# Channels-first input and context, gates joined with the last projection, and three products of high and low parts for the routed heads' projections

## The chip, the cores and the metric

The kernel runs on one NeuronCore of a Trainium2 chip. The core has TensorE (matmuls and transposes; PE in the profile, its weight loads PEld), VectorE (DVE), ScalarE (ACT), GpSimd (POOL) and SyncE (SP, which here only issues DMAs). Each has its own in-order queue of instructions, and they wait for each other by semaphores. The metric is the device time of one execution in microseconds, the median of several runs.

## What is computed

A post-norm decoder layer on 16 sequences (b) of 256 tokens and 256 channels. Cut to what matters:

```python
def local_attention(x):            # 16 heads of 64, rotary, window 128 and the window before it
    q, k, v = split(x @ W_qkv)     # 256 -> 3 * 1024
    sim = rope(q) @ rope(k).T; sim = where(mask, -max, sim)
    return (softmax(sim) @ v) @ W_out
def cross_attention(x, c):         # one head of 256
    q, k, v = x @ Wq + bq, c @ Wk + bk, c @ Wv + bv
    return softmax(q @ k.T / 16) @ v
def routed_heads(x):               # 16 heads of 16
    q, k, v = (heads(x @ W.T + b) for W, b in ((Wq, bq), (Wk, bk), (Wv, bv)))
    q = (q / norm(q) + query_embedding) * softplus(temperature)
    h = softmax(q @ k.T / 4) @ v
    gates = softmax(h @ Wr.T + br); sw = softmax(h @ Ws.T + bs)
    factor = 2 * (sw[0] * sum(sw) + sw[1] * 3 * sum(top3(gates)))
    return (h * factor) @ Wp.T + bp
x = layernorm(x + local_attention(x))
x = layernorm(x + cross_attention(x, ctx))
x = layernorm(x + routed_heads(x))
```

## The kernel before

A sequence is 256 tokens, held as two tiles of 128 rows (T = 2), and 256 channels as two blocks of 128 (KC = 2). Every sequence goes through the same steps, each a named piece of work, and a step has a part on each engine that takes part in it.

**The order.** `PLACES` gives each step a place in a batch, `LATER` shifts that place for one engine, and batch b adds 80 b. Each engine's program is the list of all steps of all 16 batches sorted by that number, so work of several batches lies interleaved. Nothing else sets the order. The steps write their results into a ring of seven PSUM banks in TensorE's order; `ring.take` makes TensorE wait until the bank's last use has been read (`bank_read` names the semaphore).

**The steps the change touches.**
- `xT`: x of a batch is loaded with tokens on partitions (`x_in`). TensorE transposes it by four 128x128 transposes against `ident` (L516), ScalarE copies the bank to `x_t_high` (type fp32r), VectorE makes `x_t_low` = bank - high (L873).
- `unit`: twelve of them per batch, the q, k and v projections of the local attention. Each is made of three products, `SPLIT_PRODUCTS`: high x high, high x low, low x high, all in fp32r (L555 for q and k, L565 for v). The low part of x times the low part of the weights is left out. `split` makes the high and low parts of the weights once, at the start, out of ten loaded chunks.
- `cT`: the same transposition for the context, `c_in` to `c_t`, copied by ScalarE. `xk` and `xv` project `c_t`.
- `x2T`, `fq`, `fk`, `fv`: x after the second layernorm is transposed into `x_t` (the tensor `x2_t`; the profile leaves numbers out of names) and projected by `by_row` (L524) or `by_column` (L532) in plain fp32. The code issues four matmuls for each; the profile has eight, since each fp32 matmul is carried out as two instructions. An fp32r matmul is one instruction.
- `hT`, `gate`, `ffn`: the routed heads' output is transposed into `h_t`. `gate` multiplies it with 17 gate columns (L524, `gate_ws`), `ffn` with the 256 columns of `fwp`. VectorE adds the gate bias and takes the maxima (`gate`), ScalarE takes the exponential (`gate_exp`), VectorE works out the factor (`factor`), and `sum3` reads the bank of `ffn`, multiplies by the factor and adds x (L1112), then normalizes.

The steps around it: `scores`, `mask`, `exp`, `norm`, `turn`, `values`, `y` are the local attention of two heads each (`pack` is its rearranging DMA), `m_scores`, `m_max`, `m_turn`, `m_again`, `m_exp`, `m_values`, `m_back` the routed heads' attention, `stack_q` and `stack_k` its rearranging DMAs.

## Time and profile before

| | |
|---|---|
| median of 3 runs | 1217.61 us (1215.93 to 1219.45) |
| the profiled execution's own time | 1217.06 us |
| its span in the trace | 1215.3 us |
| busy: PE, DVE, ACT, POOL | 1172.8, 856.3, 670.2, 574.3 us |
| matmul instructions | 9216 |
| matmul chain's share of the chain that ended last | 94% |

The span is what the trace shows between first and last instruction; 1.8 us of the execution's time lie around it. A group's busy time counts the time in which one of its instructions was running, and the running times of neighbouring matmuls overlap: so the pace of TensorE is read from the distance between starts, not from the duration of one matmul.

### The profile page before, as it was taken

What the parts mean: (1) busy time and instruction counts of PE and PEld (TensorE: products, weight loads), DVE (VectorE), ACT (ScalarE), POOL (GpSimd) and SP (SyncE); (2) the same over time, 40 slices, a digit from 0 to 9 for tenths busy, and PEclk for the clock granted to TensorE, in tenths of its full rate; (3) what the DMA queues carried; (4) which work ended last, traced back from release to release, by engine and by line L of the source; (5) the groups of instructions that cost most, each with busy time, mean ns of one, the idle gap of its engine ahead of it and who ended that gap; (6) DMA issues with size and microseconds to landing.
All of it is one profiled execution on the core that took longest, in us unless ns stands there. A gap on an engine that the chain in (4) does not pass through costs nothing.

```text
span 1215.3 us, 29022 instructions
## 1 busy us (share of the span) xinstructions
PE 1172.8 (97%) x9216; PEld 963.9 (79%) x9216; DVE 856.3 (70%) x2807; ACT 670.2 (55%) x2047; POOL 574.3 (47%) x921
## 2 busy tenths in 40 slices
PE   4999999999999999999999999999999999999876
PEld 4788888888888888888888888888888888887654
DVE  5565576676768677776876768677676867767876
ACT  3565455565555556555555555555555555656343
POOL 4544745444554544555364354534455454453330
PEclk9999999999999999999999999999999999999998
DMA  9222222312322222223322322321232232221221
GB/s 287 70 62 53 66 70 68 83 41 60 72 67 71 73 61 65 61 65 83 71 53 73 73 55 65 88 63 49 72 76 62 69 76 57 59 60 47 56 62 34
DMA packets 81304, 85.05 MB, mean 70 GB/s; under 512 B 12802, under 2 KB 68226, under 8 KB 81154
## 3 DMA queue, kind: packets, MB, share of 16 engines
q1 hardware_dynamic: 81156, 83.20, 27.2%
q8 instruction: 78, 1.28, 0.5%
q14 instruction: 70, 0.57, 0.2%
HBM read 19.96 MB, written 4.19 MB: 20 GB/s over the span
## 4 chain that ended last, share of the span: by engine, by line
PE 94%; DVE 2%; DMA 1%; issue 1%; POOL 1%; ACT 1%; SPq 0%; POOLq 0%; DVEq 0%; ACTq 0%
PE bank L555 15%; PE bank L524 10%; PE y_bank L609 10%; PE bank L565 8%; PE bank L584 7%; PE bank L532 7%; PE bank L595 5%; PE bank L705 5%; PE bank L576 5%; PE bank L516 3%; PE bank L574 3%; PE bank L676 3%; PE bank L693 3%; PE bank L635 3%; PE bank L597 2%; PE bank L652 2%
## 5 line engine op out<-in xcount | busy, mean ns | idle before, releaser
L486 POOL TENSOR_SCALAR probs<-probs,row_inv 128x128 f32<-128x128 f32 (+1 forms) x512 | 210.9, 430 | 389.9 <-DVE row_inv L958 387.4
L765 ACT ACTIVATE probs<-scores,neg_max 128x128 f32<-128x128 f32 (+1 forms) x512 | 226.8, 451 | 93.6 <-DVE neg_max L950 82.5
L966 DVE TENSOR_REDUCE m_max<-bank 128x2 f32<-128x512 f32 x256 | 162.2, 681 | 49.3 <-PE bank L676 49.1
L950 DVE CUSTOM_DVE_ANT_0 scores<-bank,mask_s 128x128 f32<-128x128 f32 (+1 forms) x512 | 151.3, 351 | 60.5 <-PE bank L576 60.0
L479 POOL TENSOR_TENSOR qk_rot<-qk_rot,rope_sin 128x512 f32<-128x512 f32 x128 | 164.4, 1290 | 44.7 <-DVE rope_sin L939 44.6
L825 ACT ACTIVATE m_probs<-bank 128x512 f32<-128x512 f32 x256 | 136.2, 598 | 76.5 <-PE bank L693 76.4
L938 DVE TENSOR_TENSOR qk_rot<-bank,rope_s 128x512 f32<-128x512 f32 x128 | 88.0, 688 | 87.6 <-PE bank L555 84.4
L502 POOL TENSOR_TENSOR q_inv<-q_ss,power 128x4 f32<-128x4 f32 x128 | 128.6, 1021 | 9.9 <-DVE q_ss L1058 9.9
L609 PE MATMUL y_bank<-wout_s,o_t 128*128 128x256 f32 x512 | 129.6, 386 | 0.0
L776 ACT ACTIVATE probs_t<-bank 128x384 f32<-128x384 f32 x256 | 107.8, 491 | 38.6 <-PE bank L584 38.6
L555 PE MATMUL bank<-x_t_high,wqkv_high 128*128 128x256 f32 x512 | 115.7, 308 | 9.0 <-DVE x_t_low L873 8.9
L609 PEld LDWEIGHTS y_bank<-wout_s,o_t 128*128 128x128 f32 x512 | 90.8, 190 | 17.0 <-issue 5.3
L555 PE MATMUL bank<-x_t_high,wqkv_low 128*128 128x256 f32 x512 | 103.0, 283 | 0.0
L584 PE MATMUL bank<-ident,probs 128*128 128x128 f32 x768 | 102.9, 274 | 0.0
L555 PE MATMUL bank<-x_t_low,wqkv_high 128*128 128x256 f32 x512 | 102.8, 282 | 0.0
L765 ACT ACTIVATION_READ_ACCUMULATOR probs<-scores,neg_max 128x1 f32 x512 | 100.0, 195 | 0.0
L555 PEld LDWEIGHTS bank<-x_t_high,wqkv_high 128*128 128x128 f32 x512 | 80.5, 191 | 17.2 <-DVE wqkv_low L892 9.3
L584 PEld LDWEIGHTS bank<-ident,probs 128*128 128x128 f32 x768 | 86.5, 140 | 7.1 <-issue 5.3
L782 ACT ACTIVATE o_t<-bank 128x256 f32<-128x256 f32 x128 | 46.8, 380 | 74.8 <-PE bank L597 74.8
L939 DVE TENSOR_TENSOR rope_sin<-bank,rope_s 128x512 f32<-128x512 f32 x128 | 86.9, 679 | 0.0
L595 PE MATMUL bank<-probs_t,v 128*64 128x256 f32 x512 | 80.3, 392 | 0.1
L555 PEld LDWEIGHTS bank<-x_t_high,wqkv_low 128*128 128x128 f32 x512 | 79.7, 191 | 0.0
(161 smaller groups left out, 2346.9 us busy)
## 6 DMA issues: line engine op xcount, KB each, us to landing
qk_t<-qk_rot SPq DMA_DIRECT2D x256, 128.0 KB, 2.5
fk_parts<-fk_high SPq DMA_DIRECT2D x128, 64.0 KB, 2.1
fq_parts<-fq_high SPq DMA_DIRECT2D x128, 64.0 KB, 2.1
x_in<-in_x SPq DMA_DIRECT2D x16, 256.0 KB, 2.8
c_in<-in_ctx_in SPq DMA_DIRECT2D x16, 256.0 KB, 3.0
z<-in_x SPq DMA_DIRECT2D x16, 256.0 KB, 2.9
fk_parts<-fk_low SPq DMA_DIRECT2D x64, 64.0 KB, 2.1
fq_parts<-fq_low SPq DMA_DIRECT2D x64, 64.0 KB, 2.1
```

The lines of the kernel that those rows point to most:

```text
L479: nc.gpsimd.tensor_tensor(tile, tile, rope_sin[n % 2][:, :], ALU.add).then_inc(rot_done, 1)
L486: ins = nc.gpsimd.tensor_scalar(tile, tile, row_inv[:, n % STAT_SLOTS, t:t + 1], 1.0, ALU.mult, ALU.mult)
L502: nc.gpsimd.tensor_tensor(q_inv[:, some], q_ss[:, some], power[:, some], ALU.pow)\
L524: ins = nc.tensor.matmul(bank[:, t * C:t * C + width], src_t[:, k, t * P:(t + 1) * P], w[:, k, 0:width], start=(k == 0), stop=(k == KC - 1))
L555: ins = nc.tensor.matmul(bank[:, half * N:(half + 1) * N], (wqkv_high, wqkv_low)[w][:, k, at:at + P], (x_t_high, x_t_low)[mine][:, k, :], ...
L584: ins = nc.tensor.transpose(bank[:, j * P:(j + 1) * P], probs[:, n % P_SLOTS, j * P:(j + 1) * P], ident[:, :])
L595: nc.tensor.matmul(out_rows[e][:, 0:N], v[e][:, 0, :], tiles[e][:, 0:N], start=True, stop=False)
L609: ins = nc.tensor.matmul(y_bank[:, t * C:(t + 1) * C], o_t[:, i % O_SLOTS, t * P:(t + 1) * P], wout_s[:, i, :], start=(i == 0 and t == 0), ...
L765: ins = nc.scalar.activation(probs[:, n % P_SLOTS, lo:hi], scores[:, n % S_SLOTS, lo:hi], ACT.Exp, bias=neg_max[:, at, t:t + 1], scale=-1. ...
L825: nc.scalar.activation(m_probs[:, n % MP_SLOTS, :], ring.bank("m_again", b, m)[:, :], ACT.Exp)\
L950: ins = nc.vector.tensor_tensor_reduce(out=scores[:, n % S_SLOTS, lo:hi], in0=ring.bank("scores", b, h)[:, lo:hi], in1=mask_s[:, lo:hi], s ...
L966: nc.vector.tensor_reduce(m_max[:, quad % 2, at:at + 2], both(ring.bank("m_scores", b, m)), AX.X, ALU.max, negate=True).then_inc(m_max_don ...
```

## The change

- x and the context are given to the kernel with channels on partitions as well (`x_cols`, `ctx_cols`, arranged on the host). `x_in` and `c_t` are loaded in that form. `xT` has no part on TensorE: ScalarE copies `x_in` to `x_t_high`, VectorE subtracts. `cT` is only a DMA.
- `fq`, `fk`, `fv` become three fp32r products each, as the units are. Their weights are split at the start as chunks 10 to 12, through `x2_kept` as a waiting place; `x2T` writes a high part (ScalarE) and a low part (VectorE).
- `gate` and `ffn` become one matmul of 273 columns, one bank per token tile. ScalarE copies the 256 columns to `out_s`, `sum3` reads them from there; the gate columns are read by VectorE from the two banks. The copies wait for the gate sum.
- The loads at the start are put in another order (the identity later), and `PLACES` and `LATER` have new numbers throughout.

```diff
 PLACES = {
...
-    "unit": (-43.56, -38.23, -34.14, -26.8, -17.36, -3.68, -3.14, 6.91, 17.95, 19.04, 26.06, 27.68),
+    "unit": (-30.25, -28.25, -17.92, -10.83, -7.05, -5.45, 3.74, 4.84, 24.38, 26.74, 30.1, 33.76),
...
-    "scores": (0, 1.79, 15.22, 29.67, 33.2, 52.3, 59.31, 64.54),
+    "scores": (0, 16.73, 29.42, 40.45, 40.94, 55.47, 60.29, 79.07),
...
-                         "gate": (gate_sum_done, 1), "ffn": (ffn_read, 1)}
+                         "ffn": (ffn_read, T)}
...
                     if name == "xT" and b + 1 < B:
-                        sp.wait_ge(*ring.is_ready("xT", b, 0))
-                        sp.dma_start(x_in[:, :, :], rows(x, b + 1)).then_inc(x_loaded, 16)
+                        sp.wait_ge(x_low_done, b + 1)
+                        sp.dma_start(x_in[:, :, :], columns(x_cols, b + 1)).then_inc(x_loaded, 16)
                     elif name == "cT" and b + 1 < B:
-                        sp.wait_ge(*ring.is_ready("cT", b, 0))
-                        sp.dma_start(c_in[:, :, :], rows(ctx_in, b + 1)).then_inc(c_loaded, 16)
+                        sp.wait_ge(*ring.is_ready("xv", b, 0))
+                        sp.dma_start(c_t[:, :, :], columns(ctx_cols, b + 1)).then_inc(c_loaded, 16)
...
+                def by_row_split(step, src, w):
+                    bank = ring.take(pe, *step)
+                    for t in range(T):
+                        for j, (mine, part) in enumerate(SPLIT_PRODUCTS):
+                            for k in range(KC):
+                                ins = nc.tensor.matmul(bank[:, t * C:(t + 1) * C], src[mine][:, k, t * P:(t + 1) * P],
+                                                       w[part][:, k, :], start=(j == 0 and k == 0),
+                                                       stop=(j == 2 and k == KC - 1))
+                    ins.then_inc(ring.filled(*step), 1)
...
                     elif name == "fq":
-                        pe.wait_ge(x2_t_done, b + 1)
-                        by_row(step, x2_t, square["fwq"], C)
+                        if b == 0:
+                            pe.wait_ge(split_low, N_CHUNKS)
+                        pe.wait_ge(x2_high_done, b + 1)
+                        pe.wait_ge(x2_low_done, b + 1)
+                        by_row_split(step, (x2_t_high, x2_t_low), (fw_high[0], fw_low[0]))
                     elif name == "fk":
-                        by_column(step, x2_t, square["fwk"])
+                        by_column_split(step, (x2_t_high, x2_t_low), (fw_high[1], fw_low[1]))
...
-                    elif name == "gate":
+                    elif name == "ffn":
                         pe.wait_ge(h_t_done, b + 1)
-                        by_row(step, h_t, gate_ws, NG)
-                    elif name == "ffn":
-                        by_row(step, h_t, square["fwp"], C)
+                        bank = ring.take(pe, *step)
+                        for k in range(KC):
+                            ins = nc.tensor.matmul(bank[:, 0:C + NG], h_t[:, k, i * P:(i + 1) * P], wp_gate[:, k, :],
+                                                   start=(k == 0), stop=(k == KC - 1))
+                        ins.then_inc(ring.filled(*step), 1)
...
+                    elif name == "ffn":
+                        act.wait_ge(*ring.is_ready(*step))
+                        act.wait_ge(gate_sum_done, b + 1)
+                        if b:
+                            act.wait_ge(out_stored, b * 16)
+                        nc.scalar.activation(out_s[:, i, :], ring.bank(*step)[:, 0:C], ACT.Copy).then_inc(ffn_read, 1)
...
                     if name == "xT":
-                        low_part(x_t_low, step, x_t_high, x_high_done, x_low_done)
+                        dve.wait_ge(x_high_done, b + 1)
+                        nc.vector.tensor_tensor(x_t_low[:, :, :], x_in[:, :, :], x_t_high[:, :, :].bitcast(F32),
+                                                ALU.subtract).then_inc(x_low_done, 1)
...
-                        for t in range(T):
-                            ins = nc.vector.scalar_tensor_tensor(z[:, 2, t, :], ring.bank("ffn", b, 0)[:, t * C:(t + 1) * C],
-                                                                 gsmall[:, 11, t:t + 1], x2_kept[:, b % X2_SLOTS, t, :],
-                                                                 ALU.mult, ALU.add)
+                        for t in range(T):
+                            ins = mark(nc.vector.scalar_tensor_tensor(z[:, 2, t, :], z[:, 2, t, :], gsmall[:, 11, t:t + 1],
+                                                                      x2_kept[:, b % X2_SLOTS, t, :], ALU.mult, ALU.add))
```

How the new numbers move instructions is seen in the three places below; rows of each engine's program in its order, x4 meaning four alike.

TensorE in the middle of the run, before, around the gate and the transposition of x for the next batch (L524 the gate columns, L565 a v unit, L516 the transposes, L555 a q or k unit, L584 `turn`):

```order
L524 MATMUL bank<-gate_ws,h_t 128x17 x4
L565 MATMUL bank<-wqkv_high,x_t_high 128x512 x2
L565 MATMUL bank<-wqkv_low,x_t_high 128x512 x2
L565 MATMUL bank<-wqkv_high,x_t_low 128x512 x2
L516 MATMUL bank<-ident,x_in 128x128 x4
L555 MATMUL bank<-x_t_high,wqkv_high 128x256 x2
```

The same engine after the change, around the joined matmul (L759; L599 a v unit, L620 `turn`, L749 `m_back`, L589 a q or k unit):

```order
L599 MATMUL bank<-wqkv_high,x_t_high 128x512 x2
L599 MATMUL bank<-wqkv_low,x_t_high 128x512 x2
L599 MATMUL bank<-wqkv_high,x_t_low 128x512 x2
L759 MATMUL bank<-wp_gate,h_t 128x273 x4
L620 MATMUL bank<-ident,probs 128x128 x6
L749 MATMUL bank<-ident,h_sums 128x128 x2
L589 MATMUL bank<-x_t_high,wqkv_high 128x256 x2
```

The matmuls of 17 columns and the transposes of x have gone from TensorE's program, and between them and the next unit stands nothing in their place.

TensorE after the change, from the transposition of x after the second layernorm (L535 with `x_kept`) to the first product of `fq` (L552; L645 is `y`, L729 `m_again`, L712 `m_scores`):

```order
L535 MATMUL bank<-ident,x_kept 128x128 x4
L620 MATMUL bank<-ident,probs 128x128 x6
L589 MATMUL bank<-x_t_high,wqkv_high 128x256 x2
L589 MATMUL bank<-x_t_high,wqkv_low 128x256 x2
L589 MATMUL bank<-x_t_low,wqkv_high 128x256 x2
L589 MATMUL bank<-x_t_high,wqkv_high 128x256 x2
L589 MATMUL bank<-x_t_high,wqkv_low 128x256 x2
L589 MATMUL bank<-x_t_low,wqkv_high 128x256 x2
L645 MATMUL y_bank<-wout_s,o_t 128x256 x2
L729 MATMUL bank<-fq_parts,fk_parts 128x256 x4
L712 MATMUL bank<-fk_parts,fq_parts 128x256 x4
```

Before, one unit and two `turn` steps stood there; now one unit, one `turn`, one `y` and several steps of the routed heads' attention.

ScalarE after the change, around the two new copies (L877, to the tile `z` as `out_s`; L860 is `m_exp`, L767 copies of whole banks, L815 the copies of `turn`, L804 `exp`):

```order
L860 ACTIVATE m_probs<-bank 128x512 x2
L767 ACTIVATE v<-bank 128x512
L877 ACTIVATE z<-bank 128x256 x2
L815 ACTIVATE probs_t<-bank 128x384 x2
L767 ACTIVATE x_t<-bank 128x512
L804 ACTIVATE probs,row_sum<-scores,neg_max 128x128
```

The copies, which wait for VectorE's gate sum, now stand ahead of the copies of `turn`, of the transposed x1 and of the next exponentials.

## Rows read from the trace of the kernel before

**Rows 1.** Page: busy time of each engine, and granted clock by slice.

```profile
PE 1172.8 (97%) x9216; PEld 963.9 (79%) x9216; DVE 856.3 (70%) x2807; ACT 670.2 (55%) x2047; POOL 574.3 (47%) x921
...
PEclk9999999999999999999999999999999999999998
```

**Rows 2.** Windows: busy us (instructions) of each engine in four stretches.

```profile
core 0: us, PE busy (x) PEld busy (x) DVE busy (x) ACT busy (x) POOL busy (x), PEclk, DMA share, GB/s
0.00:60.00 60.00, 41.29 (x283) 35.42 (x284) 32.10 (x85) 25.99 (x74) 28.40 (x39) 0.94 0.62 181
...
300.00:600.00 300.00, 300.00 (x2403) 248.99 (x2401) 219.48 (x723) 169.85 (x525) 147.53 (x238) 1.00 0.28 68
600.00:900.00 300.00, 300.00 (x2407) 248.19 (x2407) 220.06 (x732) 172.53 (x535) 147.21 (x239) 1.00 0.27 67
...
1140.00:1215.00 75.00, 53.32 (x420) 36.54 (x420) 55.17 (x169) 26.12 (x55) 15.00 (x22) 0.88 0.18 49
```

**Rows 3.** Groups on TensorE by shape: count, busy us, mean ns, idle before.

```profile
L524 PE MATMUL bank<-fwq_s,x_t 128*128 128x256 f32 x128 | 30.4, 380 | 0.7 <-ACT x_t L729 0.7
...
L524 PE MATMUL bank<-gate_ws,h_t 128*128 128x17 f32 x128 | 17.6, 270 | 1.0 <-ACT h_t L729 1.0
```

**Rows 4.** Groups on ScalarE and VectorE by shape, same columns.

```profile
L782 ACT ACTIVATE o_t<-bank 128x256 f32<-128x256 f32 x128 | 46.8, 380 | 74.8 <-PE bank L597 74.8
...
L729 ACT ACTIVATE c_t<-bank 128x512 f32<-128x512 f32 x16 | 9.2, 574 | 0.0
...
L873 DVE TENSOR_TENSOR x_t_low<-bank,x_t_high 128x512 fp32r<-128x512 f32 x16 | 10.9, 680 | 0.0
```

**Rows 5.** Timeline of TensorE, 640 to 645: start us, us, what, count.

```profile
640.38 1.07 PE L524 MATMUL bank<-gate_ws,h_t 128*128 128x17 f32 x8
641.29 0.70 PE L565 MATMUL bank<-wqkv_high,x_t_high 128*128 128x512 f32 x2
...
642.76 0.60 PE L516 MATMUL bank<-ident,x_in 128*128 128x128 f32 x4
643.11 0.48 PE L555 MATMUL bank<-x_t_high,wqkv_high 128*128 128x256 f32 x2
643.43 0.40 PE L555 MATMUL bank<-x_t_high,wqkv_low 128*128 128x256 f32 x2
643.67 0.40 PE L555 MATMUL bank<-x_t_low,wqkv_high 128*128 128x256 f32 x2
643.91 0.40 PE L555 MATMUL bank<-x_t_high,wqkv_high 128*128 128x256 f32 x2
...
644.62 0.82 PE L584 MATMUL bank<-ident,probs 128*128 128x128 f32 x6
```

**Rows 6.** Timeline of TensorE, 1095 to 1098.

```profile
1095.24 0.66 PE L516 MATMUL bank<-ident,c_in 128*128 128x128 f32 x4
1095.73 1.89 PE L524 MATMUL bank<-fwv_s,x_t 128*128 128x256 f32 x8
1097.46 0.60 PE L643 MATMUL bank<-ident,cross_p 128*128 128x128 f32 x4
```

**Rows 7.** Timeline of all engines, 13 to 33.

```profile
13.72 0.77 PE L555 MATMUL bank<-x_t_high,wqkv_high 128*128 128x256 f32 x2 [8.88 <-DVE x_t_low L873]
...
18.11 1.66 POOL L479 TENSOR_TENSOR qk_rot<-qk_rot,rope_sin 128x512 f32<-128x512 f32 x1 [11.16 <-DVE rope_sin L939]
...
18.54 1.77 DVE L892 TENSOR_TENSOR wqkv_low<-x_t,wqkv_high 128x512 fp32r<-128x512 f32 x1
...
32.20 0.80 PE L574 MATMUL bank<-qk_t 64*128 64x128 f32 x4 [6.10 <-DMA qk_t<-qk_rot]
```

**Rows 8.** Timeline of all engines, 1202 to 1209.

```profile
1202.81 1.57 PE L524 MATMUL bank<-gate_ws,h_t 128*128 128x17 f32 x8 [0.75 <-ACT h_t L729]
...
1204.23 3.76 PE L524 MATMUL bank<-fwp_s,h_t 128*128 128x256 f32 x8
...
1208.08 0.87 DVE L1112 SCALAR_TENSOR_TENSOR z<-bank,gsmall,x_kept 128x256 f32<-128x256 f32 x2 [0.62 <-PE bank L524]
```

More of the change, by code:

```diff
@@ L100 @@
[L100 to L112 removed]
+    "cT": (-98.88,),
@@ new lines @@
+    "m_turn": (229.18, 241.61, 253.86, 275.45),
+    "m_exp": (240.76, 243.13, 253.11, 259.95, 275.83, 287.97, 301.29, 312.74),
+    "m_again": (248.06, 251, 263.62, 267.72, 283.39, 295.25, 304.21, 317.18),
+    "m_values": (256.27, 285.43, 301.56, 320.68),
+    "m_back": (262.6, 304.7, 313.7, 320.81),
+    "v_copy": (310.99,),
+    "hT": (339.76,),
+    "ffn": (351.8, 351.92),
+    "gate": (362.8,),
+    "factor": (365.84,),
+    "sum3": (383.75,),
+    "gate_exp": (434.16,),
+    "norm3": (438.49,),
@@ new lines @@
+    "vector": {"cT": -30.78, "cross_turn": 0.01, "cross_values": -42.41, "exp": -7.36, "factor": 0.07, "ffn": 2.3,
+               "fk": -0.33, "fqT": 16.53, "fv": -0.62, "gate": -10.46, "gate_exp": -15.04, "m_again": 11.95,
+               "m_back": 11.81, "m_exp": -20.09, "m_scores": 4.12, "m_values": -2.37, "mask": -4.06, "norm": 3.56,
+               "norm1": 45.19, "norm2": -4.08, "norm3": -21.08, "pack": 18.37, "power": -34.85, "scaled": -8.65,
+               "scores": -11.18, "soft": 2.72, "squares": 4.33, "stack_k": 0.03, "stack_q": -12.32, "sum3": -11.53,
+               "turn": -10.04, "unit": 1.12, "v_copy": 1.3, "values": 5.37, "x2T": 1.54, "xk": 11.49, "xq": 6.49,
+               "xv": -2.38, "y": -2.88, "z1": -45.79, "z2": -23.1},
@@ new lines @@
+    "gpsimd": {"cT": 0.05, "cross_norm": -2.38, "cross_scores": 0.32, "cross_values": 9.38, "fk": 18.34,
+               "fq": -27.79, "fqT": 3.34, "fv": 41.29, "gate": 12.51, "gate_exp": 10.07, "hT": 25.78, "m_back": 14,
+               "m_exp": -58.16, "m_scores": -0.69, "m_turn": -34.96, "m_values": 0.48, "mask": -65.95,
+               "norm1": -1.47, "norm3": 0.41, "pack": 8.67, "power": -2.92, "scores": -8.02, "split": -0.32,
+               "squares": -4.35, "stack_k": 44.24, "stack_q": -24.13, "sum3": -2.5, "turn": 51.19,
+               "v_copy": -70.23, "values": 0.69, "x2T": -51.85, "xT": 1.36, "xk": -1.79, "xv": -0.12, "z1": -47.18,
+               "z2": -18.98},
@@ L526, in by_row, with by_column_split @@
                     ins.then_inc(ring.filled(*step), 1)
+                def by_row_split(step, src, w):
[7 more added lines that the diff above has]
+                    ins.then_inc(ring.filled(*step), 1)
+                def by_column_split(step, src, w):
+                    bank = ring.take(pe, *step)
+                    for a in range(KC):
+                        for j, (mine, part) in enumerate(SPLIT_PRODUCTS):
+                            for k in range(KC):
+                                ins = nc.tensor.matmul(bank[:, a * N:(a + 1) * N], w[part][:, k, a * P:(a + 1) * P],
+                                                       src[mine][:, k, :], start=(j == 0 and k == 0),
+                                                       stop=(j == 2 and k == KC - 1))
+                    ins.then_inc(ring.filled(*step), 1)
                 def by_column(step, src_t, w):
@@ L806, in _ @@
                             act.wait_ge(*ring.is_ready("fv", b - 1, 0))
-                        copy(flat(x2_t), step, x2_t_done)
+                        copy(flat(x2_t_high), step, x2_high_done)
                     elif name == "fk":
```

247 lines of the change are left out of this document (113 added, 134 removed).

## The prediction

> **What bounds the kernel now.** I read the page's busy times first: TensorE is busy 97% of the span, VectorE 70%, ScalarE 55%, GpSimd 47%, at full granted clock nearly throughout [rows 1]. The windows say where the missing 3% lies: between 300 and 900 us TensorE is busy in every microsecond, 300.00 of 300.00 twice, at clock 1.00 [rows 2]. In the first 60 us it misses 18.7 us and in the last 75 us 21.7 us. So the middle of the run costs exactly what TensorE's program costs, and an instruction taken out of it shortens the run by its pace there. Pace has to be read from distances between starts. The unit at 643.11 shows why: two fp32r matmuls take 0.40 us by their row, yet the next pair starts 0.24 us later (643.43, 643.67, 643.91) [rows 5]. The group sums count that overlap (30.4 us for 128 instructions of fq is 0.237 each, the pace below is 0.216) and give me only counts [rows 3].
>
> **The change part by part.** All prices are per batch, in TensorE time, at full clock.
>
> *Transposes of x and of the context, removed.* The four of x begin at 642.76 and the next step at 643.11: 0.35 us [rows 5]. The four of the context begin at 1095.24 and the next step at 1095.73: 0.49 us [rows 6]. Together 0.84. Their copies move: x_t_high still takes one ScalarE copy, now out of SBUF, and c_t's copy of 574 ns goes [rows 4]. The loads wait for a reader of the previous batch and have most of a batch's length to land; I cost them at nothing. If the load of c_t came late, `xk` would wait for it, with everything behind it on TensorE.
>
> *Gate columns joined.* `gate` begins at 640.38, the next step at 641.29: 0.91 us for eight instructions of 17 columns each [rows 5]. They go. The last projection grows from 256 to 273 columns. No row shows that width. Its cost lies between nothing and the whole old 0.91; nearest is the fp32 projection of 256 columns, 1.73 us (1095.73 to 1097.46) [rows 6], and in proportion to columns 17/256 of it are 0.115. I take 0.12, since eight long matmuls show no fixed part that would grow. Gain 0.79.
>
> *Three products instead of fp32.* A projection of 256 x 256 costs 1.73 us now, eight instructions [rows 6]. The new one is twelve fp32r instructions of 256 columns, the very shape of a q or k unit, which runs from 643.11 to 644.62: 1.51 us with its entry, and 12 x 0.118 = 1.42 without [rows 5]. Gain 0.22 to 0.31 each; I take 0.22, as each follows other kinds of work. Three projections: 0.66. That is the part of which most is expected by type and least comes: one fp32r instruction costs 0.118 us, but 1.73/8 = 0.216 per fp32 instruction is less than twice that, and there are twelve against eight. The Trainium skill ("FP8 and Floating Point Precision", TensorE Precision Notes) says that true fp32 takes four passes through the array. By the page three passes of four would be 1.30 us and the run would end near 1175; the 1.51 of the trace gives 1185.
>
> Sum: 0.84 + 0.79 + 0.66 = 2.29 us per batch, 36.6 in 16. Two of these do not count: the first transposition of x, done while TensorE waited 8.88 us for x_t_low [rows 7], 0.35; and the last gate, which I cost with the tail, 0.79. That leaves 35.5.
>
> *Other engines.* VectorE gains the low part of x2, one more operation of the kind that takes 680 ns [rows 4], 0.68 per batch; ScalarE gains two copies of 256 columns at 380 ns and loses one of 574 [rows 4], net 0.19. With VectorE at 70% over 76 us a batch, both fit. The dependency grows too: `fq` now waits for copy and low part in turn. In the new order one `turn`, one whole unit (1.51), one `y` and three steps of the heads' attention stand between, and the unit alone outlasts the 574 ns of a copy and the 680 of a low part [rows 4]. Without that cover it would cost 0.68 a batch, 11 in all.
>
> *Start.* The first unit waits for x_t_low, which in both programs stands behind the same weight splits, so 13.72 stays. Then TensorE waits 6.10 us for the first rearranged q and k, until 32.20 [rows 7]; that DMA stands behind the load issues on SyncE, as many as before. By the diff seven units stood before the first `scores` (places up to -3.14, against 0), and now six do. One unit of 1.5 us moves behind the wait: +1.5. The weight splits added for the routed heads lie behind the others on ScalarE and VectorE and are hidden by that wait.
>
> *End.* Now the last gate starts at 1202.81 and is done at 1204.38; its VectorE chain runs beside `ffn` and is over before 1208.08 less the 0.62 of idle, at 1207.46, 3.08 us later. `sum3` starts at 1208.08: 5.27 from the start of `gate` [rows 8]. After, the joined matmul takes 3.76 x 273/256 = 4.01 (the mean granted clock is 0.88 in that window [rows 2], and 3.76 stands for what takes 1.89 at full clock [rows 6]), then the 3.08 come in line: 7.09. That is +1.8. The two copies lie beside the chain.
>
> 1217.06 - 35.5 + 1.5 + 1.8 = **1184.9**, so **1185**. The profiled execution took 1217.06 us, 0.5 under the median of 1217.61, so the forecast needs no shift to stand for a median. A change under 0.3%, 3.6 us, could not be told from none here.
>
> **The rivals.**
>
> *A: the joined matmul's copies hold up ScalarE.* The two new copies wait for the gate sum, an operation of VectorE that stands in its queue behind masks and layernorms. ScalarE takes its queue in order, and behind the copies wait the copies of `turn`, the x1 copy and the exponentials, and for these TensorE. For it: TensorE has no idle time at all in the middle, so every new wait shows. Against it: all other engines have 30% of slack or more. If ScalarE waits 1.5 us a batch and TensorE half of it or the whole, 12 to 24 come back: 1197 to 1209, I say 1200.
>
> *B: slower than before.* VectorE's subtraction of x_t_low now has both operands in SBUF. At 18.54 such an operation took 1.77 us, over GpSimd's operation that began at 18.11 and ran 1.66 (until 19.77), where the one from the bank takes 680 ns [rows 4, 7]. So it can be held up by 1.1 us, and GpSimd by it. All twelve units of the next batch wait for x_t_low. TensorE would have to lose more than 32/16 = 2.0 us a batch for a slowdown, about two such holds in line each time, x_t_low and then the rotations or normalizations on GpSimd that it pushed back; at 2.5 us a batch the time is 1225. Against it: the step is placed long before its units. The Trainium skill ("SBUF — State Buffer", section "SBUF: two separate sides") describes an exclusive lock of a port pair that VectorE, with two operands from SBUF, and GpSimd share. By that rule, the trace agrees: 1.77 is what is left of GpSimd's operation plus one free run.
>
> *C: each product costs a quarter of fp32.* If fp32's 1.73 is four equal parts and three of them remain, the split projection takes 1.30: 0.21 more per projection than I take, 10 us in 48, and 1175. For it: next to fp32 neighbours a step often starts earlier by its row than its share. Against it: 1.51 and 1.42 in the rows of the same shape. The four passes of the skill's page, named above, are this rival.
>
> *D: the split brings nothing.* If weights or moving data of the new tiles run at the cold pace of entry each time (0.32 for the first pair against 0.24 [rows 5]) in each of the three products, twelve instructions cost 1.42 + 6 x 0.08 = 1.9, and 0.17 are lost instead of 0.22 won: 1185 + 48 x 0.39 = 1204. Gate and transposes alone remain.
>
> **How the numbers follow.** My forecast, 1179 to 1192, gets 0.64. A gets 0.14, C 0.11, D 0.06, B 0.04, and 0.01 is for a wash near 1217. The range of 1175 to 1204 takes in the forecast, C down to its middle, A up to most of its span, and D; it leaves out B and the outer parts of A and C, under 2 in 10. Only B is slower and only the wash the same: faster 0.95, same 0.01, slower 0.04.
>
> **What would show it.** In windows of the middle TensorE should stay at 300.00 busy; the distance of equal steps of two batches should fall by 2.3 us. The split projection should take 1.5 us from its start to the next step's, the joined matmul 1.8 to 1.85. If A is right, the middle windows miss some us, with TensorE released by ScalarE's `probs_t` or `m_probs`; if B, the released-by column names x_t_low or `probs` of GpSimd, and x_t_low's mean is over 1 us. The first `scores` should still begin near 32, after a wait of about 7.6, and the last `sum3` 7 us after the last h_t. The forecast is wrong if the new order, which I can only judge step by step, leaves gaps that no step above names, or if the end, where waits of VectorE's and GpSimd's chains follow each other, grows by more than the 1.8.

## The result, and the profile after

The changed kernel takes **1181.57 us** (1179.43 to 1182.83), beside 1218.53 (1215.93 to 1220.58) for the kernel before on the same chip: a ratio of 0.970, 95% interval 0.967 to 0.972. The forecast was 1185. The profiled execution took 1181.08 us with a span of 1179.3; before it was 1217.06 and 1215.3, so 36.0 us are to be accounted for. Two executions further below, one of the run with the low part first and one of the last run, took about twice and three times as long as the others of their kernel and are left out of the medians.

The page of the changed kernel, the busy times and the granted clock by slice, and the windows:

```profile
PE 1129.1 (96%) x9152; PEld 935.2 (79%) x9152; DVE 887.0 (75%) x2842; ACT 673.9 (57%) x2066; POOL 587.8 (50%) x921
...
PEclk9899999999999999999999999999999999999988
```

```profile
0.00:60.00 60.00, 38.13 (x261) 32.82 (x262) 31.53 (x88) 27.30 (x78) 28.79 (x39) 0.91 0.62 184
...
300.00:600.00 300.00, 299.92 (x2478) 249.96 (x2475) 235.80 (x757) 176.03 (x547) 154.31 (x246) 1.00 0.27 69
600.00:900.00 300.00, 300.00 (x2464) 250.10 (x2463) 236.87 (x753) 178.08 (x549) 160.56 (x247) 1.00 0.28 71
...
1100.00:1179.00 79.00, 51.49 (x440) 34.47 (x438) 57.73 (x178) 30.80 (x68) 14.78 (x22) 0.89 0.18 50
```

Against [rows 1, 2]: TensorE has lost 43.7 us of work and still has no idle time in the middle; VectorE went up by 31 us and ScalarE by 4, where nobody waits for it. But the first 60 us hold less TensorE work than before (38.13 against 41.29), and at the end 27.5 of 79 us are idle, where it was 21.7 of 75: work that was taken out of the two edges is only in part time won. Over the whole span 43.7 us of work went and 7.7 us of idle time came.

TensorE's timeline around the changed steps, each as start, duration, line, tiles and count. The joined matmul, with the `turn` that follows it in every batch of the middle:

```profile
342.43 2.01 PE L759 MATMUL bank<-wp_gate,h_t 128*128 128x273 f32 x8
344.28 0.82 PE L620 MATMUL bank<-ident,probs 128*128 128x128 f32 x6
```

the last projection of the kernel before, followed by a v unit (before):

```profile
372.23 1.89 PE L524 MATMUL bank<-fwp_s,h_t 128*128 128x256 f32 x8
373.77 0.81 PE L565 MATMUL bank<-wqkv_high,x_t_high 128*128 128x512 f32 x2
```

and two split projections near the end, fv and fq:

```profile
1099.37 0.59 PE L552 MATMUL bank<-fwv_high,x_t_high 128*128 128x256 f32 x2
...
1100.98 1.89 PE L543 MATMUL bank<-xwv_s,c_t 128*128 128x256 f32 x8
...
1116.25 0.48 PE L552 MATMUL bank<-fwq_high,x_t_high 128*128 128x256 f32 x2
...
1117.75 0.27 PE L719 MATMUL bank<-ident,m_max 128*8 128x128 f32 x1
```

From start to the next step's start: 1.85 us for the joined matmul, 1.54 for the old last projection, 1.61 and 1.50 for the two split ones. Adding up such distances over eight batches of the middle gives this table (us per batch):

| step | before | after |
|---|---|---|
| fq, fk, fv | 1.73, 1.73, 1.73 | 1.49, 1.59, 1.42 |
| gate and last projection | 0.91 + 1.54 | 1.85 |
| transposes of x and context | 0.35 + 0.44 | 0 |
| twelve units | 18.50 | 18.16 |
| scores | 4.80 | 5.30 |
| all the rest | 40.32 | 39.70 |
| whole batch | 72.05 | 69.51 |

A marker for the edges is `xq`, one step that each batch has once: the first of them starts at 92.99 us before and 92.22 after, the distances between the sixteen starts sum to 1037.1 and 1001.9, and 85.2 us follow the last one in both kernels. So 0.8 + 35.2 + 0.0 = 36.0. That doesn't make the edges free. Sixteen batches at the middle's gain of 2.54 would be 40.6 us; 36.0 came, so the edges took 4.6 back. Where they did is told with the start and the end below.

### The profile page after: what moved, and what is told of

Same layout as the page of the kernel before. It is cut to its first block, busy times and chain, and to the rows that moved or that the text cites. A ratio compares the mean times of both kernels' runs of the same rounds, so it can differ in the third digit from the quotient of the medians.

```text
span 1179.3 us, 28939 instructions
## 1 busy us (share of the span) xinstructions
PE 1129.1 (96%) x9152; PEld 935.2 (79%) x9152; DVE 887.0 (75%) x2842; ACT 673.9 (57%) x2066; POOL 587.8 (50%) x921
## 4 chain that ended last, share of the span: by engine, by line
PE 92%; SPq 3%; DVE 2%; issue 1%; POOL 1%; DMA 1%; ACT 1%; POOLq 0%; DVEq 0%; ACTq 0%
PE bank L589 15%; PE y_bank L645 9%; PE bank L599 8%; PE bank L620 7%; PE bank L631 6%; PE bank L741 5%; PE bank L610 5%; PE bank L571 5%; PE bank L552 4%; PE bank L608 4%; PE bank L729 3%; PE bank L712 3%; PE bank L535 3%; PE bank L759 2%; PE bank L633 2%; PE bank L685 2%
## 5 line engine op out<-in xcount | busy, mean ns | idle before, releaser
L498 POOL TENSOR_TENSOR qk_rot<-qk_rot,rope_sin 128x512 f32<-128x512 f32 x128 | 175.3, 1370 | 233.5 <-DVE rope_sin L980 233.4
L804 ACT ACTIVATE probs<-scores,neg_max 128x128 f32<-128x128 f32 (+1 forms) x512 | 226.1, 447 | 39.3 <-DVE neg_max L991 37.2
L860 ACT ACTIVATE m_probs<-bank 128x512 f32<-128x512 f32 x256 | 136.6, 595 | 55.0 <-PE bank L729 51.1
L815 ACT ACTIVATE probs_t<-bank 128x384 f32<-128x384 f32 x256 | 110.8, 487 | 63.9 <-PE bank L620 63.9
L589 PE MATMUL bank<-x_t_high,wqkv_high 128*128 128x256 f32 x512 | 113.9, 304 | 13.2 <-DVE x_t_low L930 13.2
L645 PE MATMUL y_bank<-wout_s,o_t 128*128 128x256 f32 x512 | 126.4, 379 | 0.0
L620 PE MATMUL bank<-ident,probs 128*128 128x128 f32 x768 | 104.7, 272 | 0.0
L589 PE MATMUL bank<-x_t_high,wqkv_low 128*128 128x256 f32 x512 | 103.7, 284 | 0.0
L589 PE MATMUL bank<-x_t_low,wqkv_high 128*128 128x256 f32 x512 | 103.6, 284 | 0.0
L645 PEld LDWEIGHTS y_bank<-wout_s,o_t 128*128 128x128 f32 x512 | 93.2, 190 | 12.4 <-issue 0.4
L804 ACT ACTIVATION_READ_ACCUMULATOR probs<-scores,neg_max 128x1 f32 x512 | 98.2, 192 | 0.0
L589 PEld LDWEIGHTS bank<-x_t_high,wqkv_high 128*128 128x128 f32 x512 | 82.2, 193 | 18.5 <-DVE wqkv_low L935 13.2
L620 PEld LDWEIGHTS bank<-ident,probs 128*128 128x128 f32 x768 | 89.1, 141 | 5.8
L767 ACT ACTIVATE v<-bank 128x512 f32<-128x512 f32 x64 | 38.2, 596 | 94.3 <-PE bank L599 94.3
```

The lines of the kernel that those rows point to most:

```text
L498: nc.gpsimd.tensor_tensor(tile, tile, rope_sin[n % 2][:, :], ALU.add).then_inc(rot_done, 1)
L589: ins = nc.tensor.matmul(bank[:, half * N:(half + 1) * N], (wqkv_high, wqkv_low)[w][:, k, at:at + P], (x_t_high, x_t_low)[mine][:, k, :], ...
L620: ins = nc.tensor.transpose(bank[:, j * P:(j + 1) * P], probs[:, n % P_SLOTS, j * P:(j + 1) * P], ident[:, :])
L645: ins = nc.tensor.matmul(y_bank[:, t * C:(t + 1) * C], o_t[:, i % O_SLOTS, t * P:(t + 1) * P], wout_s[:, i, :], start=(i == 0 and t == 0), ...
L804: ins = nc.scalar.activation(probs[:, n % P_SLOTS, lo:hi], scores[:, n % S_SLOTS, lo:hi], ACT.Exp, bias=neg_max[:, at, t:t + 1], scale=-1. ...
L815: nc.scalar.activation(probs_t[:, n % PT_SLOTS, :], ring.bank("turn", b, h)[:, 0:3 * P], ACT.Copy).then_inc(turned_done, 1)
```

## The experiments

Each run was timed beside the kernel before on the same chip; ratios are to that kernel. A batch is what the table above measures. The pace of the changed kernel to compare with is 69.5 us, its median 1181.6.

**The three projections in fp32 again**, everything else as changed.

```diff
-by_row_split(step, (x2_t_high, x2_t_low), (fw_high[0], fw_low[0]))
+by_row(step, x2_t_high, fw_high[0], C)
```

> The changed kernel (1181.6 us, two equal steps of neighbouring batches to be compared) with fq, fk, fv in plain fp32 again: one copy of x2, no low parts, no second subtraction on VectorE; places unchanged. If a split projection costs 1.51 us against 1.73 (my step), each batch gets 0.66 longer and the run ends near 1192. If it costs 1.30 (rival C), 1.29 per batch and about 1202. If it brought nothing (rival D), 1182 or less. A middle window stays at full TensorE busy time in all cases.

Measured: 1195.46 us, ratio 0.981 (0.980 to 0.983), 13.9 over the changed kernel; the batch 70.38, 0.87 longer. The steps themselves went from 4.50 to 5.06 us, +0.56; the other 0.3 lie in the steps around them, y and the units above all. In this kernel's timeline one fp32 projection and its follower:

```profile
326.76 1.97 PE L542 MATMUL bank<-fwq_high,x_t_high 128*128 128x256 f32 x8
328.56 0.27 PE L717 MATMUL bank<-ident,m_max 128*8 128x128 f32 x1
```

1.80 us, against 1.50 for the split one at the same place. The split is worth 13.9 us here, more than the 10.6 of the sum because of those neighbours, and neither nothing (rival D) nor the 20 of rival C. What it is worth is less than the type suggests: twelve instructions at 0.118 against eight at 0.216.

**Only the product of the high parts** (the other two products of fq, fk and fv are left out).

```diff
-for j, (mine, part) in enumerate(SPLIT_PRODUCTS):
+for j, (mine, part) in enumerate(SPLIT_PRODUCTS[:1]):
```

> The changed kernel with only the first of the three products in fq, fk, fv (high x high); the two with low parts are left out of the computation, their low parts are still made. Removes 24 fp32r matmuls a batch: at 0.118 to 0.126 us each 2.8 to 3.0 per batch, 45 to 48 in all, 1134 to 1137, if TensorE is still all that bounds. Rival: with TensorE at 66.8 us a batch the others no longer keep up everywhere (VectorE would be at 78%): TensorE gets idle time in the middle windows and a third or more of the 46 does not come.

Measured: 1155.2 us, ratio 0.948 (0.946 to 0.950): 26.4 less, not 46. The steps did shrink as reckoned, 4.50 to 1.97, 2.53 us a batch, but the batch only by 1.57. Timeline, then the window of the middle, then TensorE's waits (engine and line waited for, us in total, times, longest):

```profile
316.52 0.71 PE L552 MATMUL bank<-fwq_high,x_t_high 128*128 128x256 f32 x4
317.37 0.27 PE L719 MATMUL bank<-ident,m_max 128*8 128x128 f32 x1
```

```profile
300.00:600.00 300.00, 297.20 (x2432) 243.16 (x2431) 241.06 (x772) 182.76 (x568) 163.40 (x253) 1.00 0.28 72
```

```profile
PE bank L729 <- DVE fv L1091: 2.7, 11, 0.5
PE bank L712 <- DVE xv L1037: 2.4, 11, 0.4
```

Now VectorE's reading of the seven banks is late by up to half a microsecond in two places of most batches, and the scores take 0.6 longer. Covers that were ample at 69.5 us a batch are used up near 68. A forecast of pace from TensorE's instructions alone held here for the change itself, about 2.5 us a batch, and not for another 2.5 on top of it.

**The 17 gate columns as matmuls of their own**, into the same bank.

```diff
-ins = nc.tensor.matmul(bank[:, 0:C + NG], h_t[...], wp_gate[:, k, :], ...)
+nc.tensor.matmul(bank[:, 0:C], h_t[...], wp_gate[:, k, 0:C], ...)
+ins = nc.tensor.matmul(bank[:, C:C + NG], h_t[...], wp_gate[:, k, C:C + NG], ...)
```

> The changed kernel with the joined matmul cut in two again in the same bank: per tile, 256 columns and then 17 columns by matmuls of their own, all else unchanged. My step says 0.91 for the gate's matmuls less 0.12 for the width: 0.79 per batch, 12.6 in all, 1194. Rival: the short matmuls were cheap and the gain came from the new order around them: under 0.3 per batch, 1186 or less.

Measured: 1189.6 us, ratio 0.976 (0.975 to 0.978), 8.0 over the changed kernel; the profiled span is 9.4 longer. The batch is 70.23, +0.72, and the step 1.85 to 2.54, +0.69. Its timeline:

```profile
341.74 1.03 PE L759 MATMUL bank<-wp_gate,h_t 128*128 128x256 f32 x4
342.60 0.52 PE L762 MATMUL bank<-wp_gate,h_t 128*128 128x17 f32 x4
342.97 1.11 PE L759 MATMUL bank<-wp_gate,h_t 128*128 128x256 f32 x4
```

Four instructions of 17 columns take 0.37 us, 0.09 each, where 17 of 273 columns would be 6% of a long one. Why the total is 3 us under sixteen times 0.72, 11.5, is half seen: the distances between the sixteen `xq` add 9.3, the end adds 1.5, and the start was 1.3 us earlier in this run. Its work is the same there; TensorE began 0.64 us earlier (12.54, not 13.18), for which I have no cause. The first `xq` lies at 90.4 in the run with fp32 projections too, so single executions differ by 1 to 2 us at the start, and a difference of that size there proves nothing.

**x transposed on TensorE again**, with the order of the changed kernel (TensorE's and the copies' places for `xT` are those of its tables). x is loaded by tokens again, and the identity is loaded as second, as before.

```diff
+if name == "xT":
+    pe.wait_ge(x_loaded, (b + 1) * 16)
+    transposed(step, x_in)
-nc.scalar.activation(flat(x_t_high), flat(x_in), ACT.Copy)
+copy(flat(x_t_high), step, x_high_done)
```

> The changed kernel with x loaded by tokens, transposed by TensorE and read from a bank, as before; context and all else unchanged, the place of the step too. My step says 0.35 per batch in 15 batches: 5.3, 1187. It also gives the subtraction its operand from the bank: if VectorE's two operands in SBUF cost it time (rival B's first half), the mean of x_t_low falls from its present value to 680 ns here and GpSimd's L498 operation gets shorter. Rival: one more user of the ring of banks makes waits, over 10 us.

Measured: 1203.4 us, ratio 0.987 (0.985 to 0.989): 21.8 more than the changed kernel, four times what was expected; the batch is 71.09. The transposes are 0.53 of it, scores went from 5.30 to 6.47. TensorE and ScalarE in one batch:

```profile
568.72 0.60 PE L534 MATMUL bank<-ident,x_in 128*128 128x128 f32 x4
569.25 0.49 PE L612 MATMUL bank<-qk_t 64*128 64x128 f32 x4
...
570.84 0.49 PE L612 MATMUL bank<-qk_t 64*128 64x128 f32 x4 [0.67 <-issue]
```

```profile
569.41 0.60 ACT L769 ACTIVATE x_t_high<-bank 128x512 fp32r<-128x512 f32 x1 [2.26 <-PE bank L534]
569.91 0.83 ACT L774 ACTIVATE xk_t<-bank,xbk_c 128x256 f32<-128x256 f32 x2
```

ScalarE stood 2.26 us waiting for the transposes, and behind that waited the copy of xk_t. Whose bank the second scores wanted, the profile doesn't name (`issue`); the copy of xk_t ended at 570.74 and they began at 570.84, which fits. Two runs follow this up.

**The same, with ScalarE's copy of x behind the copies of xk_t and of one probs_t.**

```diff
-"xT": -3.59
+"xT": -1.2
```

> The kernel with x transposed on TensorE (1203.4 us), with one difference: on ScalarE the copy of x_t_high stands behind the copies of xk_t and one of probs_t in place of ahead of them. Theory: the 0.67 us that TensorE's second scores waited in each batch (its bank is that of xk, whose copy was queued behind x_t_high, which waited 2.26 us for the transposes) goes, and with it 14 x 0.67 = 9.4 us or a little more; what is left over the changed kernel is the transposes' own 0.35 to 0.53 a batch, 6 to 9 us: 1188 to 1194. Rival: another wait takes its place, since ScalarE still waits for the transposes somewhere, and the time stays at 1198 to 1204.

Measured: 1201.63 us, ratio 0.986 (0.984 to 0.987), the batch again 71.09. The rival holds. The scores are back at 5.30, the wait there is gone, and as much (1.17 us a batch) appears between the steps behind them (VectorE, then TensorE):

```profile
569.89 0.69 DVE L915 TENSOR_TENSOR x_t_low<-bank,x_t_high 128x512 fp32r<-128x512 f32 x1
```

```profile
570.73 1.07 PE L743 MATMUL bank<-m_probs,v_wide 128*32 128x256 f32 x16 [1.09 <-DVE x_t_low L915]
```

The products with the values of the routed heads take the bank of the transposes, and VectorE reads that bank last, behind four masks.

**The same, with VectorE's low part ahead of xq_t and of the masks as well.**

```diff
+"vector": {"xT": -2.0, ...}
```

> As the run with x transposed on TensorE and the ScalarE copy behind xk_t (1201.6 us), with one more difference: VectorE takes the low part of x, the last reader of the transposes' bank, ahead of xq_t and of the eight masks, not behind the first four masks. In that run the wait of 0.67 us at scores was gone, and a new one of 1.09 us stood at the products with the values of the routed heads, released by x_t_low at 570.49: 13.0 us in 12 turns. Theory: the transposes' own price is small (0.53 us a batch), and the rest of the 20 us is the time that their bank stays full; with both readers early the 1.09 goes and the time falls by 13 to 17: 1185 to 1191. Rival: the masks, now some 1.3 us later, or xq_t, make TensorE wait in turn, and the time stays at 1197 or over: then transposes on TensorE cost 20 us in this order wherever their readers stand.

Measured: 1260.89 us, ratio 1.035 (1.033 to 1.037); the batch is 75.3. The rival holds again, and dearly. VectorE's wait for x_t_high now blocks xq_t, whose bank the scores take:

```profile
DVE x_t_low L915 <- ACT x_t_high L769: 63.2, 17, 4.6
```

```profile
601.42 0.49 PE L612 MATMUL bank<-qk_t 64*128 64x128 f32 x4 [3.54 <-DVE xq_t L1041]
```

So a transposition on TensorE costs its 0.5 us and a bank of the ring, held until two other engines in line have read it. Wherever I put the readers, something queued behind one of them held a bank too. That no place exists is not shown: the order of before carried the same step for 0.35 us and without a wait [rows 5]. The 20 us are thus the price of putting the step back into an order made without it, not what it cost before.

**The order of before with the work of the changed kernel**, twice: the new or moved steps (`gate` in `ffn`, the two copies, the load of the context, the last three weight splits) put into the old tables by hand. In the second, only the load of the context stands elsewhere on SyncE:

```diff
-"sync": {"cT": 123.0,
+"sync": {"cT": 49.5,
```

> The changed kernel's work under the numbers of the kernel before: its PLACES and LATER, with new numbers only for what is new or must move (the three further splits, the joined matmul's two tiles, the gate sum, exponential, factor and sum3 behind it, the low part of x2 on VectorE, the load of c_t on SyncE). If what leaves TensorE's program is all that counts, as in my sum, a batch takes 69.5 to 70 us here too and the run ends within 1% of 1181.6, at 1180 to 1193. Rival: the new order is part of the gain, and under the old one TensorE waits somewhere in each batch: over 71 us a batch and over 1200.

> The changed kernel's work in the order tables of before, as in the run with 1406 us, but with the load of the next context placed right behind this batch's xv on SyncE, 73 us earlier than in that run. In that run TensorE waited 81.3 us in 15 turns at xk for c_t, and the clock fell to 0.94. Theory 1: that late load was the cause of nearly all of it, and the other waits (29.8 us for rope_sin, 12.7 for m_max) were drawn behind it. Then the order of before carries the new work nearly as well as the new order, and the 0.46 us a batch that the sum did not foresee are what the new order is worth: 1181.6 + 16 x 0.46 = 1189, anything from 1182 to 1196. Theory 2: the old order with the new steps put in by hand has waits of its own, on masks and rotations: TensorE still misses over 1 us a batch in the middle windows, and the time is over 1200.

Measured: 1406.15 us, ratio 1.154 (1.153 to 1.156), then 1286.39, ratio 1.056 (1.054 to 1.057). In the first the context came late in every batch, which is the case of the prediction's sentence on the load of c_t:

```profile
632.68 3.78 PE L569 MATMUL bank<-c_t,xwk_s 128*128 128x256 f32 x8 [5.60 <-DMA c_t<-in_ctx_cols]
```

xk ran at half pace behind the wait, 3.57 us where it is 1.73 elsewhere, and xv took 2.75: each wait was paid again in clock (0.94 over the middle). With the load 73.5 places earlier (a batch has 80) these 120 us are gone, and theory 2 stands for the rest: TensorE misses 18 us in 300, at clock 0.97, above all by waits on rotations and maxima.

```profile
300.00:600.00 300.00, 281.90 (x2244) 232.09 (x2244) 210.55 (x689) 159.25 (x495) 139.65 (x219) 0.97 0.26 63
```

```profile
PE bank L606 <- DVE rope_sin L978: 29.8, 11, 2.7
PE bank L717 <- DVE m_max L1005: 13.3, 16, 2.7
```

These runs can't price the new order, since the places that I put in by hand may be the fault. They do price the work among the old neighbours: fq, fk, fv take 1.49, 1.60, 1.42, the same as in the new order, but the joined matmul takes 1.65, with a v unit behind it as the old last projection had:

```profile
374.02 2.01 PE L757 MATMUL bank<-wp_gate,h_t 128*128 128x273 f32 x8
375.67 0.83 PE L597 MATMUL bank<-wqkv_high,x_t_high 128*128 128x512 f32 x2
```

So 17 more columns cost 0.11 (1.54 to 1.65), and the join is worth 0.91 + 1.54 - 1.65 = 0.80, close to the predicted 0.79. In the new order a `turn` follows and not a unit, and the distance is 1.85.

**The start.** The last four runs concern SyncE's loads. First, the fifteen loads that nobody needs before the cross attention, behind the first pack of q and k, in the changed kernel:

```diff
+if b == 0 and i == 0:
+    late_loads()      # xwq, xwk, xwv, wp_gate twice, nine rows and columns, ones
```

> The changed kernel with the 15 loads of weights and biases that nothing needs before the first y (cross-attention weights, joined last projection, rows, columns, the ones) issued behind the first pack of q and k on SyncE, not ahead of it. If SyncE's queue of issues is what holds the first scores until 32.9, they begin near 27 (four issues and 3.8 us to landing after GpSimd's second rotation), TensorE's wait of 8.7 shrinks by about 5, and the run ends near 1176. Rival: the second pack and the following ones now come behind the 15 loads, 7 us of issues, and the wait only moves to the next scores: within 2 us of 1181.6.

Measured: 1177.12 us, ratio 0.967 (0.966 to 0.969), 4.5 under the changed kernel. The first scores start 8.1 us earlier, at 24.79 and not 32.88, but the first that need the second pack then wait. TensorE:

```profile
24.79 0.49 PE L611 MATMUL bank<-qk_t 64*128 64x128 f32 x4 [2.02 <-DMA qk_t<-qk_rot]
...
36.95 0.80 PE L611 MATMUL bank<-qk_t 64*128 64x128 f32 x4 [2.80 <-DMA qk_t<-qk_rot]
```

and SyncE's queue, where the reason shows, 0.51 us from load to load and the second pack right behind the last:

```profile
22.98 0.60 SPq L409 DMA_DIRECT2D xwq_s<-in_xwq  x1
...
30.67 5.36 SPq L448 DMA_DIRECT2D qk_t<-qk_rot  x8
```

All fifteen behind the second pack:

> As the run with the late loads behind the first pack of q and k (1177.1 us), but behind the second pack. There the second pair of scores waited 2.80 us for its rearranged q and k at 36.95 us, behind thirteen loads that had been put between the packs. Theory: these 2.8 us go and TensorE does not fall to the lower clock there: 1174, at least under 1176. Rival: the second pack is limited by the rotations on GpSimd and not by the loads, and the time stays at 1177, or the loads, later now, keep the third pack, and it stays too.

Measured: 1180.71 us, ratio 0.969 (0.968 to 0.970), not to be told from the changed kernel. The wait of 2.80 went and one of 4.64 came, at 45.26 us, for the third pack: the loads are as long wherever they stand in one piece.

The same edit (behind the first pack) in the kernel before:

> The kernel before, with nothing changed but the loads of the later weights, put behind the first pack of q and k on SyncE. There TensorE waited 6.10 us for the first rearranged q and k, until 32.20 us. Theory: the wait belongs to the queue of load issues and not to the change, and 4 to 5 us are gained here as in the changed kernel (1177.1 against 1181.6): 1213 to 1215. Rival: in the kernel before, whose first q and k are ready later, the wait is limited by the rotations, and the time stays within 2 us of 1218.

Measured: 1224.0 us, ratio 1.005 (1.004 to 1.006): slower by half a per cent, against both theories. The first scores come 5.2 us earlier (27.05), and then the eighteen loads, 11 us of SyncE, keep the second pack:

```profile
41.62 0.80 PE L577 MATMUL bank<-qk_t 64*128 64x128 f32 x4 [11.37 <-DMA qk_t<-qk_rot]
```

Five loads behind each of the first three packs, in the changed kernel:

```diff
-if b == 0 and i == 0:
-    late_loads()
+if b == 0 and i < 3:
+    late_loads(i)
```

> The late loads of the changed kernel in three parts of five, behind the first, second and third pack of q and k. SyncE needs 0.51 us to issue one load (22.98 to 30.67 us for the fifteen behind the first pack), and in that run (1177.1 us) the second pack's scores waited 2.80 us for them; with all fifteen behind the second pack (1180.7) the third pack's waited 4.64. Theory: five in a row are 2.5 us of SyncE and fit between two packs, so both waits go: 1172 to 1175. Rival: the packs follow each other closer than SyncE has time for five loads, or TensorE then waits for something else at the start, and the time is that of the run with all behind the first pack, 1176 to 1179.

Measured: **1173.71 us**, ratio 0.964 (0.962 to 0.966), 7.9 under the changed kernel, the fastest version here that computes the whole result (one product alone is faster and leaves two out). Of the waits at scores only the first is left, and the first 60 us hold 44.80 us of TensorE's work instead of 38.13:

```profile
25.19 0.49 PE L614 MATMUL bank<-qk_t 64*128 64x128 f32 x4 [2.02 <-DMA qk_t<-qk_rot]
```

```profile
0.00:60.00 60.00, 44.80 (x315) 38.56 (x316) 34.23 (x100) 31.07 (x89) 31.83 (x44) 0.97 0.67 190
```

## Why the prediction was right, and where it was off

**What bounds the kernel: right for the middle.** The middle windows stay full and its pace gave 40.6 us, where the sum had 36.6. The edges took 4.6 back, where the forecast had 4.4 (0.35 and 0.79 that do not count, 1.5 and 1.8). So 36.0 came for a forecast of 32.2. Both halves are near, but their parts are not, and part of the closeness is luck: what the named steps gave is 2.08 a batch and not 2.29, 3.4 us too little, and 7.4 us came from steps that the sum did not name.

**Projections: right.** 0.69 a batch by the table, 0.56 when the split alone is undone (0.87 with its neighbours), 0.66 predicted. The 1.51 of a unit was the right row; the trace has 1.42 to 1.59. The Trainium skill ("FP8 and Floating Point Precision", TensorE Precision Notes) counts four passes for fp32; three products of four would be 1.30 us, an estimate from that page and the 1.73. The trace doesn't bear the 1.30 out: the leanest took 1.42. The four passes themselves are not refuted: four matmuls of four passes in 1.73 us are 0.108 a pass, but an fp32r instruction took 0.118, and each step has its entry on top. Rivals C and D are out.

**Transposes: right in size, half the story.** 0.79 against 0.84. What the sum did not hold is the bank: putting those of x back into this order costs 21.8 us, where their own time is 8.5 (0.53 a batch).

**Gate: too high in this order.** 0.60 against 0.79. The joined matmul took the 1.85 that the prediction names, and the width cost 0.11 where it said 0.12. The step that failed is the price of the old last projection: 1.73 was carried over from a projection that another kind of step follows, while `fwp` itself, with a v unit behind it, took 1.54. So 0.31 were added (1.54 to 1.85) and not 0.12, and of these 0.31 the width is 0.11 and the new follower, a `turn`, 0.20.

**The rest: not foreseen, 0.46 a batch in our favour.** It is spread over entries into steps: by the table the units gave 0.34 and the rest 0.62 (the product with cross_pt 0.28, y 0.12, xq and xk_t,xq_t 0.10 each, the others less), and the scores lost 0.50. The largest is a change of follower, the routed heads' products before and a v unit after (first pair before, second pair after):

```profile
315.86 1.89 PE L652 MATMUL bank<-xv,cross_pt 128*128 128x256 f32 x8
317.68 0.74 PE L693 MATMUL bank<-fq_parts,fk_parts 64*128 64x256 f32 x8
...
308.38 1.89 PE L685 MATMUL bank<-xv,cross_pt 128*128 128x256 f32 x8
309.92 0.82 PE L599 MATMUL bank<-wqkv_high,x_t_high 128*128 128x512 f32 x2
```

In the old order with the new work the product xk_t,xq_t takes 1.64 and xq 1.82, as before, and not the 1.54 and 1.73 of the new order. That it belongs to the order is likely; no run here gives the order's worth by itself.

**Start: the +1.5 came, and larger.** These are the rows of the changed kernel:

```profile
24.10 1.64 POOL L498 TENSOR_TENSOR qk_rot<-qk_rot,rope_sin 128x512 f32<-128x512 f32 x1 [2.44 <-DVE rope_sin L980]
24.54 1.76 DVE L935 TENSOR_TENSOR wqkv_low<-xk_t,wqkv_high 128x512 fp32r<-128x512 f32 x1
...
32.88 0.80 PE L608 MATMUL bank<-qk_t 64*128 64x128 f32 x4 [8.68 <-DMA qk_t<-qk_rot]
```

The first scores came 0.7 late and after a wait of 8.68 us (foreseen: near 32, 7.6), and TensorE's idle time in the first 60 us grew from 18.7 to 21.9. The first `xq` starts 0.8 early all the same, since 3.9 us less work stands ahead of it: the transposes of x and context (2.3 us of TensorE time there), `xv`, which now stands behind `xq` (1.7), one `turn` less (0.8) and cheaper scores (0.6), against 1.5 more for the same units, of which more ran at the slow pace behind a wait. I priced the wait as given. It was the one thing that could be bought, with 7.9 us in it.

**End: not +1.8 where I put it, but more elsewhere.** From the joined matmul to `sum3`:

```profile
1166.83 2.11 PE L759 MATMUL bank<-wp_gate,h_t 128*128 128x273 f32 x8 [0.75 <-ACT h_t L767]
1168.06 0.18 DVE L1117 TENSOR_TENSOR gates<-bank,gate_bs 128x17 f32<-128x17 f32 x1 [2.04 <-PE bank L759]
1168.98 0.18 DVE L1117 TENSOR_TENSOR gates<-bank,gate_bs 128x17 f32<-128x17 f32 x1 [0.74 <-PE bank L759]
...
1172.04 0.88 DVE L1154 SCALAR_TENSOR_TENSOR z<-z,gsmall,x_kept 128x256 f32<-128x256 f32 x2
```

5.21 us, where I had 7.09 and before it was 5.27 [rows 8]. The step that failed is the 4.01 us: I carried the low clock of before's last `ffn` (3.76) over to this one, and it ran at full pace, 2.11. What the sum missed is that the end is no place where work is time. Behind the last `xq` TensorE has 4.9 us less to do (57.4 and not 62.3) and exactly that much more idle time: 1.8 between its steps (17.4 for 15.6) and 3.0 behind its last matmul (10.3 for 7.3). Waits for VectorE, ScalarE and the rearranging DMAs fill it, and in the profiled pair nothing that was taken out there became time. Single executions differ, though: behind the last `xq` the runs with other loads, unchanged there, have 83.8 to 85.3 us, and the kernel before with other loads 88.1. What the edges cost is known to some 2 us, no better.

**Rival A fell**: no middle window misses more than 0.08 us. ScalarE does stand idle at the copies behind the gate sum, 19.8 us in 13 turns and so the 1.5 a batch of the rival, but nobody waits for it. **Rival B fell in its first half**: x_t_low with both operands in SBUF takes as long as from the bank (columns: busy us, mean ns, idle before):

```profile
L930 DVE TENSOR_TENSOR x_t_low<-x_in,x_t_high 128x512 fp32r<-128x512 f32 x16 | 11.0, 686 | 0.0
```

No GpSimd operation met it but for the last 0.03 us of one. Where one does, the hold is real: 1.76 us for a weight split beside a rotation above (24.10 and 24.54), which is the 1.20 left of the rotation and 0.56, a little less than a free run of 0.68. The Trainium skill ("SBUF — State Buffer", "SBUF: two separate sides") has this exclusive lock, and the trace agrees. B's sign on the time came true elsewhere: the run with the low part first is slower than before by 43 us, through a queue, as B had it, though not through a lock.

## What to carry to other kernels

When one engine has no gap, price each edit in distances between starts of equal shape, and of equal followers: the old last projection was taken at 1.73 and took 1.54 where it stood. Count that pace for the middle alone; at an end where TensorE waits for the others, 4.9 us less of work gave little or no time. The total came within 3.4 us here, with errors of 3.4 and 7.4 us against each other. Add what a step holds beside its own time: a ring bank stays taken until its last reader, and in a tight order one more such step cost 20 us with 8.5 of work in it, and moving its readers moved the wait or made it worse. Look at the queue that issues DMAs as at any engine: fifteen loads were 7.7 us of it, and cut in pieces that fit between the urgent ones they were worth 7.9 us, in one piece 4.5, nothing that could be told, or, with eighteen in the kernel before, a loss of 5.8.

## What the runs showed of the hardware beyond that

- A fp32 128x256 matmul is two instructions of 0.216 us, an fp32r one a single instruction of 0.118: three fp32r products cost 82 to 92% of one fp32 product here (1.42 to 1.59 of 1.73), not 75%.
- The same eight fp32 instructions of 256 columns are followed by the next start after 1.54 us (last projection, v unit behind it), 1.64 (xk_t,xq_t, q or k unit behind it), 1.73 (transposes, y or another fp32 projection behind it) or 1.82 (the routed heads' products behind it), in the middle of the kernel before. The follower isn't all: xk_t,xq_t with a q or k unit behind it takes 1.54 after the change. Why is not shown.
- An fp32 instruction of 17 columns costs 0.09 to 0.11 us, nearly that of an fp32r one of 256 (0.118).
- A wait is followed by slow matmuls: after the waits of the changed kernel that end at 13.18 and 32.88 us the pairs of fp32r matmuls stand 0.43 us apart for several microseconds, then 0.24. The granted clock shows the second (0.87 over the first 40 us) and not the first: it reads 1.00 for the first 20. With a wait of some 5.5 us in each batch xk ran at half pace every time, and the mean granted clock was 0.94.
- One load costs SyncE's queue 0.43 to 0.6 us, 256 KB hardly more than a vector of biases (0.7 and some single rows of 1.1 to 3.4 aside), and a pack of q and k, four DMAs, 2.6 to 2.7.
